# Graph attention in 23 visits of 55 target nodes instead of 24 of 53, with VectorE's work reordered and early gathers ungated

### Which function is being tuned?

```python
def _L1_gnn_ref(x, edge_index, rms_w, W_down, Wl, Wr, att, W_up):
    ...
    x = x * jax.lax.rsqrt(ms + EPS) * rms_w
    x = x @ W_down
    loop = jnp.arange(n, dtype=edge_index.dtype)
    src = jnp.concatenate([edge_index[0], loop])
    dst = jnp.concatenate([edge_index[1], loop])
    xl = (x @ Wl).reshape(n, H, D)
    xr = (x @ Wr).reshape(n, H, D)
    msg = xl[src] + xr[dst]
    act = jnp.where(msg > 0, msg, NEG_SLOPE * msg)
    e = jnp.einsum('ehd,hd->eh', act, att)
    m = jax.ops.segment_max(e, dst, num_segments=n)
    p = jnp.exp(e - m[dst])
    denom = jax.ops.segment_sum(p, dst, num_segments=n)
    alpha = p / (denom[dst] + 1e-16)
    out = jax.ops.segment_sum(alpha[..., None] * xl[src], dst, num_segments=n)
    out = out.reshape(n, HID)
    return out @ W_up
...
edge_index = jnp.stack([src, dst])
x = _layernorm(x + _L0_gnn_ref(x, edge_weight, L0_gnn_bias, edge_index), axis=-1)
x = _layernorm(x + _L1_gnn_ref(x, edge_index, ...), axis=-1)
x = _layernorm(x + _L2_gnn_ref(x, edge_index, L2_gnn_W, L2_gnn_b), axis=-1)
x = _layernorm(x + _L3_gnn_ref(x, src, dst, ...), axis=-1)
```

### Which lines change?

A block has 55 targets and there are 23 of them. Where an edge range begins is now found in steps of 8 edges (FINE) and no longer of 32 (GROUP), so the tables of the search are four times as wide in groups. The loads of starting values take 56 rows (messages) and 64 rows (scores) per block, overlapping into the next block, and xr is loaded in 64 rows. On VectorE the weighing now comes ahead of the first `bent` of a visit, two maxima ahead of the third `bent`, the fourth maximum and the best ahead of the fourth, and the end of a block (`finish`) goes from unit 1 to unit 3. On ScalarE `take_shifted` comes ahead of `keep_sums`. GpSimd's gathers of the second and third visit no longer wait for message products. The weight fetches move to earlier visits.

```diff
 PART = P // 2
 QUAD = HALF // P
 PAIR = 2 * P
-SUB = 53
+SUB = 55
 SUBS = -(-NODES // SUB)
 SUB_TILES = 8
 WINDOW = SUB_TILES * P
 GROUP = 32
 ROW_GROUPS = 6
+FINE = 8
+ROW_FINES = GROUP // FINE * ROW_GROUPS
 ROW_EDGES = GROUP * ROW_GROUPS
 ROUNDS = -(-P * ROW_EDGES // WINDOW)
 EDGES_HELD = (ROUNDS + 1) * WINDOW + P * ROW_EDGES
...
         iota_i = m.sb("iota_i", [P, ROWS], I32)
         row_i = m.sb("row_i", [P, 1], I32)
         node_i = m.sb("node_i", [P, SUBS], I32)
-        start_i = m.sb("start_i", [P, ROW_GROUPS], I32)
+        start_i = m.sb("start_i", [P, ROW_FINES], I32)
         row = m.sb("row", [P, 1])
         lower = m.sb("lower", [P, 1])
         held_row = m.sb("held_row", [P, 2])
         att = m.sb("att", [P, KH])
-        dst_held = m.sb("dst_held", [P, ROW_GROUPS, GROUP], I32)
+        dst_held = m.sb("dst_held", [P, ROW_FINES, FINE], I32)
         spans = m.sb("spans", [P, 2, ROW_GROUPS])
         starts = m.sb("starts", [P, 2, ROW_GROUPS])
+        fine_spans = m.sb("fine_spans", [P, 2, ROW_FINES])
+        fine_starts = m.sb("fine_starts", [P, 2, ROW_FINES])
         cell_nodes = m.sb("cell_nodes", [P, 2, CELLS])
         cell_hit = m.sb("cell_hit", [P, 2, CELLS, ROW_GROUPS])
         sub_nodes = m.sb("sub_nodes", [P, 2, SUBS])
-        sub_hit = m.sb("sub_hit", [P, 2, SUBS, ROW_GROUPS])
+        sub_hit = m.sb("sub_hit", [P, 2, SUBS, ROW_FINES])
         found = [m.sb(f"found{n}", [P, P]) for n in range(3)]
         most = [m.sb(f"most{n}", [P, 1]) for n in range(3)]
         cell_first = m.sb("cell_first", [P, 1])
...
             nc.vector.tensor_scalar(cell_nodes[:, 1, :], cell_nodes[:, 0, :], float(CELL - 1), None, ALU.add)
             nc.vector.tensor_scalar(sub_nodes[:, 1, :], sub_nodes[:, 0, :], float(SUB - 1), None, ALU.add)
             nc.vector.tensor_scalar(starts[:, 1, :], starts[:, 0, :], float(GROUP), None, ALU.add)
+            nc.vector.tensor_scalar(fine_starts[:, 1, :], fine_starts[:, 0, :], float(FINE), None, ALU.add)
             nc.vector.tensor_scalar(g["cell_base"][:, :], row[:, :], float(CELL), None, ALU.mult)
             dve.drain()
             nc.vector.tensor_scalar(starts[:, 0, :], starts[:, 0, :], -1.0, FAR_EDGE, ALU.mult, ALU.add)
+            nc.vector.tensor_scalar(fine_starts[:, 0, :], fine_starts[:, 0, :], -1.0, FAR_EDGE, ALU.mult, ALU.add)
             dve.wait_ge(ranges_loaded, 16)
-            nc.vector.tensor_reduce(spans[:, 0, :], dst_held[:, :, :], AX.X, ALU.min)
-            nc.vector.tensor_reduce(spans[:, 1, :], dst_held[:, :, :], AX.X, ALU.max)
+            by_group = dst_held[:, :, :].rearrange("p (r f) n -> p r (f n)", f=GROUP // FINE)
+            nc.vector.tensor_reduce(spans[:, 0, :], by_group, AX.X, ALU.min)
+            nc.vector.tensor_reduce(spans[:, 1, :], by_group, AX.X, ALU.max)
             dve.drain()
-            def find(nodes, hit, count):
-                wide = [P, count, ROW_GROUPS]
+            def find(nodes, hit, spans, starts, count, groups):
+                wide = [P, count, groups]
                 nc.vector.tensor_tensor(hit[:, 0], nodes[:, 1, :].unsqueeze(2).to_broadcast(wide),
                                         spans[:, 0, :].unsqueeze(1).to_broadcast(wide), ALU.is_ge)
                 nc.vector.tensor_tensor(hit[:, 1], nodes[:, 0, :].unsqueeze(2).to_broadcast(wide),
...
                                         ALU.mult)
                 dve.drain()
-            find(cell_nodes, cell_hit, CELLS)
+            find(cell_nodes, cell_hit, spans, starts, CELLS, ROW_GROUPS)
             for n in range(2):
                 nc.vector.tensor_reduce(found[n][:, 0:CELLS], cell_hit[:, n], AX.X, ALU.max).then_inc(found_ready, 1)
-            find(sub_nodes, sub_hit, SUBS)
+            nc.vector.tensor_reduce(fine_spans[:, 0, :], dst_held[:, :, :], AX.X, ALU.min)
+            nc.vector.tensor_reduce(fine_spans[:, 1, :], dst_held[:, :, :], AX.X, ALU.max)
+            dve.drain()
+            find(sub_nodes, sub_hit, fine_spans, fine_starts, SUBS, ROW_FINES)
             dve.wait_ge(found_turned, 2)
             for n in range(2):
                 nc.vector.tensor_reduce(most[n][:, :], found_t[n][:, :], AX.X, ALU.max)
...
     EARLY, CLEAR, LAST_FILL = BLOCKS - 3, 4, 48
-    LAST_ROW = (BLOCKS - 1) * P
+    LAST_ROW, OWN_ROWS = (BLOCKS - 1) * P, 56
     with ExitStack() as ctx:
         m = Memory(nc, ctx, "front")
         rms_w = m.sb("rms_w", [P, KB])
...
         block = m.block()
         def own_messages(engine, first, end, heads):
-            span = slice(first * SUB, end * SUB)
-            own_xl = xl_d[span, :].rearrange("(j n) (h d) -> n j h d", n=SUB, h=HEADS)
             for h in heads:
-                engine.dma_start(summed[:, first:end, h, 0:HEAD_DIM], own_xl[:, :, h, :]).then_inc(g["own_loaded"], 16)
-
-        def own_scores(engine, first, end, nodes=SUB):
-            span = slice(first * SUB, first * SUB + (end - first) * nodes)
-            scores = loop_d[span, :].rearrange("(j n) (t k) -> t n j k", n=nodes, t=2)
+                own_xl = bass.AP(xl_d.tensor, first * SUB * HID + h * HEAD_DIM,
+                                 [[HID, OWN_ROWS], [SUB * HID, end - first], [1, HEAD_DIM]])
+                engine.dma_start(summed[0:OWN_ROWS, first:end, h, 0:HEAD_DIM], own_xl).then_inc(g["own_loaded"], 16)
+
+        def own_scores(engine, first, end, nodes=PART):
             for t in range(2):
-                engine.dma_start(best[t * PART:t * PART + nodes, first:end, :], scores[t])\
+                scores = bass.AP(loop_d.tensor, first * SUB * HEADS + t * KH,
+                                 [[HEADS, nodes], [SUB * HEADS, end - first], [1, KH]])
+                engine.dma_start(best[t * PART:t * PART + nodes, first:end, :], scores)\
                     .then_inc(g["own_loaded"], 16)
         def last_scores(engine, t):
             for j in range(LAST_ROW // SUB, SUBS):
-                first, end = max(j * SUB, LAST_ROW), (j + 1) * SUB
+                first = max(j * SUB, LAST_ROW)
+                end = min(j * SUB + PART, first + 16 * ((ROWS - first) // 16))
                 engine.dma_start(best[t * PART + first - j * SUB:t * PART + end - j * SUB, j, :],
                                  loop_score[first - LAST_ROW:end - LAST_ROW, (BLOCKS - 1) % 2, t * KH:(t + 1) * KH])\
                     .then_inc(s["last_scored"], 16)
...
     LAST = SUBS * UNITS
     FIRST_FILL, LAST_FILL = 32, 24
     RAWS = len(fetched.raw)
-    FETCH_VISITS, SPLIT_VISITS = (4, 4, 5, 5, 6, 9, 12, 16, 19, 22), (5, 9, 12, 16, 19)
+    FETCH_VISITS, SPLIT_VISITS = (4, 4, 5, 5, 6, 9, 12, 15, 18, 21), (5, 9, 12, 15, 18)
     AHEAD_VISIT, AHEAD_NEEDS = 17, -(-len(fetched.mixed) * P // SUB)
     rounds = nc.values_load(g["rounds"][0:1, 1:2], min_val=1, max_val=ROUNDS)
     with nc.Fori(0, rounds) as again, ExitStack() as ctx:
...
                     sp.wait_ge(shifted, j - 2)
                 else:
                     sp.wait_ge(cleared, j + 1)
+                held = min(PART, 32 * ((ROWS - j * SUB) // 32))
                 for part in range(2):
-                    sp.dma_start(xr[j % 3][part * PART:part * PART + SUB, :].bitcast(F32),
-                                 xr_d[part][j * SUB:(j + 1) * SUB, :]).then_inc(xr_ready[j % 3], 16)
+                    sp.dma_start(xr[j % 3][part * PART:part * PART + held, :].bitcast(F32),
+                                 xr_d[part][j * SUB:j * SUB + held, :]).then_inc(xr_ready[j % 3], 16)
                 if j >= 3:
                     sp.wait_ge(hot_ready, j - 2)
                 sp.dma_start(dst[j % 3][:, :], dst_d[window].rearrange("(p t) -> p t", p=P))\
...
                 if j >= 1:
                     pool.wait_ge(src_ready[s], 16 * (j // 3 + (1 if s else 0)))
                 for t in range(SUB_TILES):
-                    if 1 <= j <= 2 and t % 2 == 0:
-                        pool.wait_ge(message_ready, (j - 1) * UNITS + 1 + t // 2)
                     if j >= 3 and t % QUAD == 0:
                         pool.wait_ge(weighed, QUADS * (j - 3) + 1 + t // QUAD)
                     pool.indirect_dma_start(got[s][:, t, :], None, xl_d,
...
                 if q == (0 if j == 0 else 2) and j + 1 < SUBS:
                     find_nodes(j + 1)
                 if q == 3 and 1 <= j <= SUBS:
+                    take_shifted(j - 1)
                     keep_sums(j - 1)
-                    take_shifted(j - 1)
                 if q == 3 and j in SPLIT_VISITS:
                     high(SPLIT_VISITS.index(j))
...
             def finish(j):
                 b = j % 2
-                whole = summed[:, j]
+                whole = summed[0:SUB, j]
                 dve.wait_ge(keep_ready, j + 1)
                 nc.vector.tensor_tensor(whole, whole, keep[b][:, :].unsqueeze(2)
                                         .to_broadcast([SUB, HEADS, HEAD_DIM + 1]), ALU.mult)
...
                 j, q = i // UNITS, i % UNITS
                 if q == 0 and 2 <= j <= SUBS + 1:
```

(34 more changed lines are left out.)

### What did one profiled run look like?

How to read it: one execution, slowest core, us unless ns; L and a number is a source line. 1 busy time by engine, 2 the same in 40 slices (tenths; PEclk the granted TensorE clock), 3 DMA queues, 4 the chain that set the end, 5 groups by cost and what they waited for, 6 DMA issues and landing times.

```text
span 1696.6 us, 19105 instructions
## 1 busy us (share of the span) xinstructions
PE 1495.4 (88%) x7184; PEld 1193.5 (70%) x7184; DVE 790.8 (47%) x1352; ACT 442.5 (26%) x723; POOL 245.4 (14%) x298
## 2 busy tenths in 40 slices
PE   3898999506888888887999999999999999999996
PEld 2887888505555555555888888888888888888885
DVE  6996665201666766675444375223113332321233
ACT  7762222103445454542111111002011000210000
POOL 1000000005455544530000001001000010000000
PEclk9997999857999999999999999999999999999998
DMA  1655343013444435432321365224006654410153
GB/s 42 176 166 183 121 104 103 18 49 110 129 156 135 123 106 166 135 96 85 123 107 50 104 229 213 86 96 149 1 0 211 199 174 149 155 37 1 59 183 105
DMA packets 100425, 196.57 MB, mean 116 GB/s; under 512 B 25550, under 2 KB 59638, under 8 KB 100334
## 3 DMA queue, kind: packets, MB, share of 16 engines
q1 hardware_dynamic: 75720, 121.00, 23.2%
q0 software_dynamic: 22992, 74.13, 12.7%
q10 hardware_dynamic: 1622, 0.22, 0.1%
HBM read 141.39 MB, written 53.92 MB: 115 GB/s over the span
## 4 chain that ended last, share of the span: by engine, by line
PE 52%; DVE 0%; ACT 0%; issue 0%; POOL 0%; DVEq 0%
PE layers_y_ps L1764 33%; PE layers_y_ps L1785 16%; PE layers_turn_ps L1748 2%; PE layers_up_ps L1732 2%; PE layers_y_ps L1801 1%; PE layers_turn_ps L1720 0%; PE layers_y_ps L1809 0%; DVE layers_parts_lo L1932 0%; DVE layers_y L1965 0%; POOL out L1705 0%; ACT layers_parts_hi L1876 0%; DVE layers_y L625 0%; DVE layers_y L2027 0%; DVE layers_ln_stats L2031 0%; DVE layers_ln_stats L619 0%
## 5 line engine op out<-in xcount | busy, mean ns | idle before, releaser
L1785 PE MATMUL layers_y_ps<-layers_parts_hi,layers_counts 128*128 128x512 f32 x464 | 143.6, 391 | 0.0
L1170 POOL DMA_INDIRECT attention_got<-xl_d,attention_src x128 | 126.5, 989 | 116.6 <-DVE attention_weighted L1415 69.7
L1785 PE MATMUL layers_y_ps<-layers_parts_lo,layers_counts 128*128 128x512 f32 x464 | 143.3, 390 | 0.0
L1764 PE MATMUL layers_y_ps<-layers_w_hi,layers_parts_hi 128*128 128x512 f32 x400 | 125.9, 396 | 0.0
L1764 PE MATMUL layers_y_ps<-layers_w_lo,layers_parts_hi 128*128 128x512 f32 x400 | 123.6, 390 | 0.0
L1764 PE MATMUL layers_y_ps<-layers_w_hi,layers_parts_lo 128*128 128x512 f32 x400 | 123.5, 390 | 0.0
L1170 POOL DMA_INDIRECT attention_got<-xl_d,heads_first_src x64 | 63.7, 995 | 411.9 <-issue 371.2
L1236 PE MATMUL attention_mix_ps<-attention_weighted,attention_hot 128*106 128x260 f32 x384 | 101.6, 399 | 5.2 <-DVE attention_weighted L1415 5.1
L1236 PEld LDWEIGHTS attention_mix_ps<-attention_weighted,attention_hot 128*106 128x106 f32 x384 | 66.4, 178 | 52.7 <-DVE attention_weighted L1415 24.3
L1201 PE MATMUL attention_row_ps<-attention_bent,edges_att_rows 128*128 128x512 f32 x192 | 102.5, 617 | 0.0
L1363 DVE TENSOR_TENSOR attention_bent<-attention_message_ps,attention_scaled 128x512 f32<-128x512 f32 x96 | 65.8, 686 | 74.0 <-ACT attention_scaled L1300 54.0
(11 more groups left out here) (306 smaller groups left out, 2904.3 us busy)
## 6 DMA issues: line engine op xcount, KB each, us to landing
layers_counts<-counts_d SPq DMA_DIRECT2D x30, 640.0 KB, 4.0
heads_dst_wide<-in_dst_held SPq DMA_DIRECT2D x25, 512.0 KB, 5.9
layers_rest<-x_d SPq DMA_DIRECT2D x23, 512.0 KB, 4.1
x_d<-layers_y POOLq DMA_DIRECT2D x20, 512.0 KB, 2.9
self_d<-layers_y POOLq DMA_DIRECT2D x20, 512.0 KB, 5.5
fetched_x<-x_d SPq DMA_DIRECT2D x17, 512.0 KB, 3.6
fetched_raw<-in_L_gnn_W_self POOLq DMA_DIRECT2D x16, 512.0 KB, 5.7
fetched_raw<-in_L_gnn_W_neigh POOLq DMA_DIRECT2D x16, 512.0 KB, 8.6
```

The source lines that it names most:

```text
L1170: pool.indirect_dma_start(got[s][:, t, :], None, xl_d, bass.IndirectOffsetOnAxis(src[s][:, t:t + 1], 0))\
L1764: last = nc.tensor.matmul(y_ps[n % 2][:, a:a + HALF], rows_in[t][:, k * P:(k + 1) * P], w[k][:, a:a + HALF], start=(k == 0 and p == 0), st ...
L1785: last = nc.tensor.matmul(y_ps[n % 2][:, a:a + HALF], counts[c % 2][:, k, :], part[k][:, a:a + HALF], start=(k == 0 and part is hi), stop= ...
```

### How fast was the old version?

| | |
|---|---|
| time, median of 3 | 1694.56 us |
| the profiled execution's own time | 1698.34 us |
| its span | 1696.6 us |
| TensorE busy, share of the span | 1495.4 us, 88% |
| VectorE busy | 790.8 us, 47% |
| ScalarE busy | 442.5 us, 26% |
| GpSimd busy | 245.4 us, 14% |
| first attention instruction on TensorE | 384.29 us |
| first instruction of the layers stage on TensorE | 790.33 us |
| mean granted TensorE clock | 0.961 |

### What was expected?

Attention was taken as bound by a ring of waits through VectorE's program order, later stages by TensorE. 1694.6 - 15.3 - 34 - 4 + 4 = 1645 us, stated as 1647 us, range 1629 to 1667 us.

### Did it help?

Change in run time: -7.0%.

The changed kernel takes 1577.15 us (median of 4, 1576.42 to 1577.61) against 1696.32 us of the kernel before, timed beside it: a ratio of 0.9297, 95% interval 0.9281 to 0.9313, some 119 us less. The time forecast was 1647 us and the range ended at 1629 us, so the kernel gained more than twice what was expected.

A forecast was written before the change was run, and what follows sets the result against it.

The forecast's parts named there:

- The start: Start of attention: loads of 56 rows instead of 53 spread better over DMA engines, gathers come sooner; 4 us gained.
- One visit less: Attention: a visit costs the same for 55 targets as for 53, so one less takes away 15.3 us.
- The shorter ring of waits through VectorE: Attention visits: some 3 us off the path from clamp to maximum, 1.5 us taken as gained, 23 times, 34 us.
- The gathers of the second and third visit without their waits: Start of attention: gathers held for message products come sooner; part of the 4 us gained there.
- The search for a block's first edge in steps of 8: Setup: 552 elements per operation instead of 144 lengthen it by about 4 us, mostly ahead of the gathered fields.
- The risk of a second round of windows: Attention: a block with over 1024 edges would run the whole loop twice, at about 1980 us; slower given 0.04.

### Why the prediction missed

**The main cause.** The kernel took 1577 us where 1647 were forecast and 1694 to 1696 was the time before. It got 7% faster above all, for about half of the gain, because the loads of attention's starting values are no longer 53 rows high. As 53-row transfers they ran on about one of the 16 DMA engines (mean share 0.08, 18 GB/s from 296 to 345 us) and held SyncE's queue for 37.00 + 18.65 us. The stores that the end of the front stage needed stood behind them, and ScalarE sat idle for 44.75 us. Giving only these loads 56 and 64 rows in the old kernel took it from 1694.9 to 1633.7 us, and giving them 59 rows, prime again, took the changed kernel from 1577 to 1643.1 us. With 55 rows and no padding at all the changed kernel kept its speed (1577.7 us). The other half is mostly the new order of VectorE's and ScalarE's work (33 us are lost with the old order put back alone) and one visit less (15 us).

**The start, forecast as 4 us gained: the step that failed.** The prediction named the right loads and said that 56 rows "should spread better" than 53, but it sized the term by the last part of the story, attention's first bend waiting until 405.78 us. The same loads had cost far more ahead of that, which the kernel before shows (stretch, length, busy us of TensorE, its weight loads, VectorE, ScalarE and GpSimd, granted clock, DMA share, GB/s):

```profile
300.00:350.00 50.00, 20.26 (x154) 18.72 (x153) 10.70 (x23) 4.74 (x11) 0.00 (x0) 0.79 0.08 17
350.00:400.00 50.00, 8.17 (x38) 7.93 (x39) 3.38 (x13) 5.38 (x6) 7.67 (x8) 0.53 0.28 77
```

TensorE was busy for 28.43 of these 100 us, and the term priced only the end of them. The new rows of the loads alone gave 61 us in the old kernel where 4 were forecast for the whole start, and that is 57 of the 70 us between the forecast and the result. In the traces the first clamp of attention came 73 us sooner (61.5 + 11.5). Of these, the rows alone give 63.8 us (427.9 to 364.1). Some 3.7 us lie ahead of the early loads and seem to go with a higher granted clock there (0.97 against 0.91 from 100 to 200 us), which differed between traces of kernels that are the same up to that point. The last 6 us or so were not split up.

**One visit less, forecast as 15.3 us because a visit costs its window of 1024 edges whatever its targets: right, with a catch.** The old visit took 15.22 us, and the trace has one less of it. But in the new order a block of 53 targets in itself costs more than one extra visit: with 53 targets in 24 visits and all else changed the kernel took 1620.5 us, 43 more. The block's result was then stored in 53 rows, and the visits took 14.93 us. With that store split into 48 and 5 rows the kernel took 1594.1 us, so the visit itself is worth 17 us. With 55 targets and a store of 53 rows and 2 it took 1596.1 us. That a 53-row transfer also slows the visits was no part of the prediction.

**The shorter ring of waits through VectorE, forecast as 1.5 us per visit and 34 us in all: right.** A visit went from 15.22 to 13.86 us, which is 22 x 1.36 = 30 us. With the old program order put back alone, the kernel took 1609.7 us and a visit 15.15 us. VectorE waited for the turned scores 2.3 us per visit before and nearly nothing after. The prediction also said that TensorE and the slack of the gathers would then be the limit. That is only in part shown: TensorE was busy for 177.4 of the 200 us from 430 to 630 us, and GpSimd waited for its lists of sources for 36.6 and 20.4 us in 17 visits, but TensorE's longest wait for gathered rows was 4.3 us in all.

**The gathers of the second and third visit without their waits, part of the 4 us: worth nothing.** With the waits put back the kernel took 1577.2 us. The 6.19 us that GpSimd had waited came from the late loads, and once these land early the wait is 0.80 us.

**The search for a block's first edge in steps of 8, forecast as 4 us against: too high.** The five wide operations went from 0.30 to 0.73 us each, and the row number that the gather of edge fields needs came at 17.25 us instead of 14.17, 3.1 us later; but the graph stage's first instruction on VectorE came only 1.4 us later (26.19 against 24.82).

**The risk of a second round of windows, at about 1980 us, did not come about.** Attention made 23 visits once.

A rule bears on the failed term. The Trainium skill, DMA: Bandwidth & Descriptors, under "Why a DMA increments its semaphore by 16 and not by 1", says that a transfer runs on the largest number of engines up to 16 that divides its slowest dimension on both sides; by it 53 and 59 rows get 1, 55 get 11, 56 get 14 and 64 get 16. The runs agree: 53 and 59 rows showed the work of 1.3 engines, and the four early loads took 37.00 us at 53 rows, 4.27 us at 55 and 3.02 us at 56. That exactly 11 or 14 engines ran is not shown.

### What carries over to other kernels?

Look at the number of rows of every transfer on the queues of SyncE and ScalarE: 53 and 59 rows, both prime, ran on about one DMA engine here, and everything behind them in the queue waited, which shows as a long issue time and a DMA share of 0.08. Overlap the rows into the next block, or split the transfer (48 + 5), when the size of a block can't be changed. And before a change near a stage boundary is sized, read the idle stretch from where it begins: a wait that ends late may be the tail of a queue that was blocked long before.

### What did the runs show of the hardware?

- The time that a load held the issuing queue grew with its rows where it sat on about one engine (41.14 us for four loads of 59 rows, 37.00 us for four of 53), and fell by a factor of 9 between 53 and 55 rows.
- A 53 KB store in 53 rows, issued ahead of small loads, made every visit 0.7 to 1.0 us longer, though the DMA engines together were busy for 0.46 to 0.49 of the time with it and without it. It cost nothing visible in the old order (15.22 us with 53 targets, 15.15 us with 55); that another ring set the pace there is the likely reason and was not tested. The small loads behind the store landed in 2.8 to 2.9 us in the median and in 2.8 us without it; the longest gathers went from 4.7 to 6.5 us and, with 53 targets, 6.8 us. How the store lengthens the visit stays open.
- TensorE's mean granted clock was 0.84 of its full 2.4 GHz from 296 to 345 us before, where TensorE was busy for 24.26 of 49 us, and 0.93 after, with 37.56 us busy. The busy time alone does not fix it: with 37.68 us busy in the same stretch, in the changed kernel with 55 rows and no padding, it was 0.90, and with 37.95 us busy, in the changed kernel with the old order, 0.97.
